# Issuing the per-batch mask load at the end of an iteration of the SP queue instead of at its start

## The chip, the cores and the metric

The kernel runs on one core of a Trainium2 chip. The metric is the device time of one execution in microseconds, the median of the runs shown. The profile comes from one more execution of the same program.

## What is computed

The reference takes x of 16 batches × 256 tokens × 256 features through two blocks, each a cross-attention part and a feed-forward part behind a gate. The part that matters here is the second block's attention, from a context of 512 features with 8 heads of 32:

```
src_trans = (einsum('bsf,of->bso', src, W_src) + b_src) * src_mask[:, :, None]
tgt_trans = (einsum('btf,of->bto', tgt, W_tgt) + b_tgt) * tgt_mask[:, :, None]
k, v = split(src_trans);  q = tgt_trans              # 8 heads of 32
scores = einsum('bthd,bshd->bhts', q, k) / sqrt(32)
scores = where(src_mask == 0, -inf, scores)
attn = softmax(scores, axis=-1)
tgt_update = einsum('bhts,bshd->bthd', attn, v)
x = x + tanh(g) * (einsum('btf,of->bto', concat(tgt, tgt_update), W_out) + b_out)
```

Both masks are the same array, mask_BxS2_fk1, a row of 256 numbers for each batch.

## The kernel before

The program has a hand-written order for each engine and counts semaphores; nothing reorders it. It runs through four stages. A is the first block's attention part, B its feed-forward network, C the second block's attention, D the second feed-forward network. Stage C works batch by batch, 16 of them, in a pipeline: over_batches calls body_c(b, s) once for each batch on PE, ACT, DVE and POOL, with s = b % 2. A body works on three batches at a time. It makes the scores of batch b for the first and the second half of the heads (hg 0 and 1), finishes batch b−1 (its second scoresT, update and out), and prepares batch b+2 (transposes of the context, k, and the transpose of the normalised x), with q and v of batch b+1 in between.

What the prediction's steps touch:

- mask_b is a pair of tiles, 128 × 256, that hold one batch's row of the mask on all partitions. mask_in(b) (line 526) loads it on the SP queue, 128 KB in all, into mask_b[b % 2], once q of batch b−2 and k of batch b−2 have been used. DVE's function biased (line 1990) multiplies by it: it adds the bias to k or q and multiplies by the mask row, in two operations at line 1996. It waits for the load's semaphore c_mask_in. In body b, DVE calls it early for q of batch b+1 and at the very end for k of batch b+2, followed by xnL_c (c_xnT_lo, line 2010). The next body begins with updateL_c (c_upT_lo, line 2015) and maxima_c (c_nmx, line 2029).
- ACT turns the maxima into sums (sums_c, line 1006). PE's scoresT_c (line 1516) of the second half of batch b−1 waits for the sums of batch b, and PE's rows_c (line 1503, a transpose of c_shift) for c_upT_lo of DVE.
- c_stack is a pair of tiles from which scores and scoresT read. The SP queue fills it: stack_c copies the split parts of k and q (c_parts, 12 copies of 128 KB for a batch, 8 first and 4 later, line 555), masks_c copies one row (neg_row, line 563), rows_c copies the shift rows that ACT made (c_rows, line 570). Before the 8 copies stack_c waits for scoresT of batch b−1, which frees the tile, and for POOL's parts of q.
- stream_c(b) (line 536) loads the context of a batch, c_ctx, 512 KB.

All transfers of stage C are issued by the SP queue, in the order of its program, in a loop over b that is called iteration b below. Masks 0 and 1 are loaded ahead of the loop.

Of the kernel before, what the change touches and what calls it, by code (L numbers as in the profile page):

```python
# [27 lines left out]
B, S, D, DC = 16, 256, 256, 512  # L28
# [90 lines left out]
def need(eng, sem, count):  # L119

    if isinstance(count, int) and count <= 0:
        return
    eng.wait_ge(sem, count)
# [49 lines left out]
def build(nc, x, ctx_in, lens, mask, g_xattn, g_ffn, w_in, b_in, g_res, g_init,  # L173
# [7 lines left out]
    with ExitStack() as whole:  # L181
# [247 lines left out]
        def row_on_all(v):  # L429
            return v.partition_broadcast(P)  # L430
# [45 lines left out]
        def turned_rows(t):  # L476

            _, _, f, turned = weight_turns[4 * t]
            rows = 512 // turned[0].shape[2]
            return [part[:, f:f + rows, :].rearrange("p f o -> p (f o)") for part in turned]  # L480
# [9 lines left out]
        def _(sp):  # L490
# [35 lines left out]
            def mask_in(b):  # L526
                need(sp, c_q_ok, b - 1)
                need(sp, c_k_ok, b - 1)
                sp.dma_start(mask_b[b % 2][:], row_on_all(mask[b])).then_inc(c_mask_in[b % 2], 16)
# [6 lines left out]
            def stream_c(b, s):  # L536
                need(sp, c_ctxT_ps, 2 * (b - 1))
                sp.dma_start(c_ctx[s][:], ctx_dram[b]).then_inc(c_ctx_in[s], 16)

            def stack_c(b, s, thirds):  # L540
                if b == 1:
                    sp.wait_ge(b_ok[3], 2 * PAIRS)
                need(sp, c_k_split, 2 * b + 2)
                need(sp, c_qlo_ok, b + 1)
                need(sp, c_sT_ps, 2 * TS * (b - 1))
                if b < 2 and 0 in thirds:
                    sp.wait_ge(s_onerow, 1)
                    sp.dma_start(c_stack[s][MASK_ROW:MASK_ROW + 1 + SHIFTS, :, :, :, :]
                                 .rearrange("p a j g (k t) -> p (a j g k) t", t=P).bitcast(F32),
                                 one_rows[:].unsqueeze(1).to_broadcast([1 + SHIFTS, 2 * QH * DK * TS, P]))\  # L550
                        .then_inc(s_ones, 16)
                for c in thirds:
                    first, step = ((Q_HI, K_HI - Q_HI), (Q_LO, K_HI - Q_LO), (Q_HI, K_LO - Q_HI))[c]
                    for j in range(QH):
                        sp.dma_start(  # L555
                            c_stack[s][c * HD:(c + 1) * HD, :, j, :, :].rearrange("p a g t -> p a (g t)").bitcast(F32),
                            c_parts[j * HD:(j + 1) * HD, first:first + step + 1:step, :, :]
                            .rearrange("p a g t -> p a (g t)").bitcast(F32)).then_inc(c_stack_in, 16)

            def masks_c(b, s):  # L560
                if b < 2:
                    sp.wait_ge(s_ones, 16 * (b + 1))
                sp.dma_start(
                    c_stack[s][MASK_ROW:MASK_ROW + 1, 1, :, :, :].rearrange("p j g t -> p (j g) t").bitcast(F32),
                    neg_row[b:b + 1, :].unsqueeze(1).to_broadcast([1, QH * DK, S])).then_inc(c_stack_in, 16)

            def rows_c(b, s, hg):
                sp.wait_ge(c_rows_ok, 2 * b + hg + 1)
                for tc in range(TS):
                    sp.dma_start(  # L570
                        c_stack[s][MASK_ROW + 1:MASK_ROW + 1 + SHIFTS, 0, :, hg, tc * P:(tc + 1) * P].bitcast(F32),
                        c_rows[hg][tc * SHIFTS * QH:(tc + 1) * SHIFTS * QH, :].bitcast(F32)).then_inc(c_rows_in, 16)
# [5 lines left out]
            masks_c(0, 0)  # L578
            stream_c(2, 0)
            for b in range(B):  # L580
                if b + 2 < B:
                    mask_in(b + 2)
                if b > 0:
                    rows_c(b - 1, 1 - b % 2, 1)
                if b + 1 < B:
                    stack_c(b + 1, 1 - b % 2, (0, 1))
                rows_c(b, b % 2, 0)
                if b + 1 < B:
                    stack_c(b + 1, 1 - b % 2, (2,))
                    masks_c(b + 1, 1 - b % 2)  # L590
                if b + 3 < B:
                    stream_c(b + 3, 1 - b % 2)
            rows_c(B - 1, 1, 1)
# [1625 lines left out]
```

## Time and profile before

| | |
|---|---|
| median of 3 runs (lowest to highest) | 701.16 us (701.14 to 702.12) |
| the profiled execution, its own time | 701.16 us |
| its span, first to last instruction | 698.7 us |
| PE busy | 643.4 us (92%) |
| DVE, ACT, POOL busy | 476.7, 445.2, 217.5 us |
| share of the chain that ended last | PE 28%, SP's queue 12%, ACT 8%, DMA 5%, DVE 4% |
| mean granted clock of PE | 0.983 |

Busy is time in which an engine executes; waits and the issue of transfers are not counted. The chain that ended last is followed back from the last instruction; at each step it goes to what released the instruction. Of the SP queue the timeline shows each issue with its start and length, while the transfer itself lands later. Stage C lies between about 284 and 600 us of the span.

### The profile page before, as it was taken

How to read it: one execution, taken by the hardware profiler on the slowest of the kernel's cores; microseconds unless marked ns; L12 is line 12 of the kernel's file. 1: busy time of each engine (PE TensorE's matmuls, PEld its weight loads, DVE VectorE, ACT ScalarE, POOL GpSimd, SP SyncE). 2: the span in 40 equal slices, each digit the busy share in tenths (PEclk: the TensorE clock that was granted, in tenths of full speed). 3: DMA queues.
4: the chain of work that ended last, by engine and by line, in shares of the span. 5: the costliest groups of instructions: out<-in, count | busy, mean ns of one | idle time of the engine just before them, and what ended most of it. 6: DMA issues, size and time to landing. Idle time of an engine off the chain costs nothing.

```text
span 698.7 us, 12470 instructions
## 1 busy us (share of the span) xinstructions
PE 643.4 (92%) x4101; PEld 459.8 (66%) x4101; DVE 476.7 (68%) x1061; ACT 445.2 (64%) x1188; POOL 217.5 (31%) x313
## 2 busy tenths in 40 slices
PE   5988899999999987889999999999999987899997
PEld 3754555554544446778888888888888865556654
DVE  7873857777767847758887787777777795343522
ACT  7666655435555532668887888788777876546452
POOL 6574424210132302224333353333322320142110
PEclk9999999999999998889999999999999999899999
DMA  8731116401000004334555444444455440001112
GB/s 274 219 116 60 61 31 149 83 1 61 1 0 1 0 1 110 79 95 112 130 132 130 107 114 111 122 106 118 109 131 130 94 93 2 0 1 61 40 52 91
DMA packets 47985, 58.11 MB, mean 83 GB/s; under 512 B 13392, under 2 KB 26546, under 8 KB 47922
## 3 DMA queue, kind: packets, MB, share of 16 engines
q1 hardware_dynamic: 47922, 57.33, 31.1%
q8 instruction: 33, 0.54, 0.3%
q14 instruction: 30, 0.25, 0.1%
HBM read 27.46 MB, written 4.19 MB: 45 GB/s over the span
## 4 chain that ended last, share of the span: by engine, by line
PE 28%; SPq 12%; ACT 8%; DMA 5%; DVE 4%; issue 3%; POOL 0%; DVEq 0%; ACTq 0%
SPq L555 10%; PE bank L1444 6%; ACT c_junk L1006 6%; PE bank L1685 4%; PE bank L1516 4%; DMA c_stack<-neg_row 3%; PE bank L1675 3%; PE bank L1676 2%; PE bank L1493 2%; SPq L570 2%; DMA c_stack<-c_rows 2%; PE bank L1533 2%; DVE c_nmx L2029 2%; PE bank L1544 1%; PE bank L1698 1%
## 5 line engine op out<-in xcount | busy, mean ns | idle before, releaser
L1006 ACT ACTIVATE c_junk<-bank,c_nmx 128x256 bf16<-128x256 f32 x256 | 117.2, 476 | 10.0 <-DVE c_nmx L2029 10.0
L1224 PE MATMUL bank<-b_o,cw 128*128 128x512 f32 x192 | 90.6, 603 | 1.8 <-ACT b_o L865 1.8
L2029 DVE TENSOR_REDUCE c_nmx<-bank 128x4 f32<-128x1024 f32 x64 | 76.3, 1215 | 4.2 <-PE bank L1493 3.9
L841 ACT ACTIVATE b_h<-bank,cb 128x512 f32<-128x512 f32 x48 | 32.9, 687 | 50.9 <-PE bank L1224 50.8
L1123 ACT ACTIVATE d_h<-bank,b_col 128x512 f32<-128x512 f32 x64 | 39.6, 686 | 39.3 <-PE bank L1676 39.3
L1028 ACT ACTIVATE c_pT<-bank 128x1024 f32<-128x1024 f32 x64 | 61.6, 1014 | 4.1 <-PE bank L1516 4.1
L1224 PEld LDWEIGHTS bank<-b_o,cw 128*128 128x128 f32 x192 | 34.2, 190 | 43.4 <-issue 39.7
L1516 PE MATMUL bank<-c_stack 99*128 99x256 f32 x256 | 46.2, 310 | 11.3 <-DMA c_stack<-c_rows 7.2
L1006 ACT ACTIVATION_READ_ACCUMULATOR c_junk<-bank,c_nmx 128x1 f32 x256 | 53.2, 208 | 0.0
L644 POOL TENSOR_SCALAR n_tmp<-n_mv 128x2 f32<-128x2 f32 x16 | 3.7, 230 | 150.8 <-DVE n_mv L1771 150.8
L1516 PEld LDWEIGHTS bank<-c_stack 99*128 99x128 f32 x256 | 35.3, 197 | 21.3 <-DMA c_stack<-c_rows 13.2
L1236 PE MATMUL bank<-b_h,cw 128*128 128x512 f32 x96 | 43.7, 593 | 0.0
L1493 PEld LDWEIGHTS bank<-c_stack 97*128 97x128 f32 x256 | 32.4, 189 | 16.7 <-DMA c_stack<-neg_row 8.0
L1493 PE MATMUL bank<-c_stack 97*128 97x256 f32 x256 | 39.0, 294 | 4.3 <-DMA c_stack<-neg_row 4.2
L1200 PE MATMUL bank<-winT,a_xsT 128*128 128x256 f32 x128 | 35.5, 401 | 2.8 <-ACT a_xsT L820 1.7
L1868 DVE TENSOR_SCALAR b_tt<-b_tt,k_tt,b_kb 128x256 f32<-128x256 f32 x48 | 20.3, 465 | 25.1 <-ACT b_tt L857 25.1
L2035 DVE TENSOR_TENSOR c_fix<-c_inv,c_sum 128x8 f32<-128x8 f32 x32 | 16.8, 526 | 29.8 <-ACT c_inv L1016 29.8
L1533 PE MATMUL bank<-c_pT,c_v 128*32 128x256 f32 x512 | 34.6, 388 | 2.4 <-ACT c_rows L1022 0.8
L1685 PE MATMUL bank<-d_h,u_sb 128*64 128x256 f32 x256 | 32.9, 388 | 0.9 <-ACT d_h L1123 0.9
L847 ACT ACTIVATE b_h<-bank,cb 128x512 f32<-128x512 f32 x24 | 16.5, 688 | 24.8 <-PE bank L1236 24.2
L2073 DVE CAST d_pT<-bank 64x256 fp32r<-64x256 f32 x16 | 6.7, 421 | 37.2 <-PE bank L1582 37.1
L1812 DVE SCALAR_TENSOR_TENSOR x_sb<-bank,gates,x_sb 128x512 f32<-128x512 f32 x16 | 12.0, 747 | 27.2 <-PE bank L1204 27.2
(226 smaller groups left out, 1645.2 us busy)
## 6 DMA issues: line engine op xcount, KB each, us to landing
c_stack<-c_parts SPq DMA_DIRECT2D x192, 128.0 KB
a_ctx<-in_ctx SPq DMA_DIRECT2D x16, 512.0 KB, 3.7
c_ctx<-in_ctx SPq DMA_DIRECT2D x16, 512.0 KB, 3.6
out_x<-x_sb SPq DMA_DIRECT2D x7, 512.0 KB, 2.9
x_sb<-in_x SPq DMA_DIRECT2D x3, 1024.0 KB, 10.4
mask_b<-in_mask_BxS_fk SPq DMA_DIRECT2D x16, 128.0 KB, 3.4
x_sb<-in_x SPq DMA_DIRECT2D x2, 512.0 KB, 6.2
wsrc_raw<-in_L_xattn_W_src SPq DMA_DIRECT2D x1, 1024.0 KB, 6.3
```

The source lines that it names most:

```text
L555: sp.dma_start(c_stack[s][c * HD:(c + 1) * HD, :, j, :, :].rearrange("p a g t -> p a (g t)").bitcast(F32), c_parts[j * HD:(j + 1) * HD, fi ...
L1006: op = nc.scalar.activation(c_junk[:, tc, j, :], scores(tc)[:, j, :], ACT.Exp, bias=c_nmx[hg][:, tc, j:j + 1], accum_out=c_sum[hg][:, tc, ...
L1028: nc.scalar.activation(c_pT[hg][:, :, q * S:(q + 1) * S], scores(q), ACT.Exp).then_inc(c_pT_ok, 1)
L1123: op = nc.scalar.activation(d_h[j % 2][:, e, :], bank[2 * (j % 2) + e][:], ACT.Gelu_apprx_tanh, bias=b1_col[:, 2 * j + e:2 * j + e + 1])
L1224: op = mm(bank[2 * u + h][:], cw1[:, c, h * P:(h + 1) * P], b_o[n % LANES][:, c, :], start=c == 0, stop=c == DK - 1)
L1236: op = mm(bank[4 + u][:], cw2[:, c, :], b_h1[u][:, c, :], start=i == 0, stop=i == DK - 1)
L1444: op = mm(dst, still[a][f], moving[b][f], start=i == 0 and f == 0, stop=i == len(PRODUCTS) - 1 and f == chunks - 1)
L1493: op = mm(scores(tc)[:, j, :], c_stack[s][0:MASK_ROW + 1, 0, j, hg, tc * P:(tc + 1) * P], c_stack[s][0:MASK_ROW + 1, 1, j, hg, :], start=T ...
L1516: op = mm(scores(q)[:, j, :], c_stack[s][rows, 1, j, hg, q * P:(q + 1) * P], c_stack[s][rows, 0, j, hg, :], start=True, stop=True)
L1533: op = mm(bank[6][j * HD:(j + 1) * HD, hg * S:(hg + 1) * S], c_v[s][:, q, h * HD:(h + 1) * HD], c_pT[hg][:, j, q * S:(q + 1) * S], start=q ...
L1685: op = mm(bank[6][half * RANK:(half + 1) * RANK, 0:HALF], u2_sb[:, 2 * j + e, :], d_h[j % 2][:, e, half * HALF:(half + 1) * HALF], start=j ...
L2029: v.tensor_reduce(c_nmx[hg][:, tc, :], scores(tc), AXIS.X, ALU.max, negate=True)\
```

## The change

In the loop of the SP queue mask_in(b + 2) moves from the start of iteration b to its end, between masks_c(b + 1) and stream_c(b + 3). Nothing else changes. Every other engine's program is the same.

```
             for b in range(B):
-                if b + 2 < B:
-                    mask_in(b + 2)
                 if b > 0:
                     rows_c(b - 1, 1 - b % 2, 1)
                 if b + 1 < B:
...
                     stack_c(b + 1, 1 - b % 2, (2,))
                     masks_c(b + 1, 1 - b % 2)
+                if b + 2 < B:
+                    mask_in(b + 2)
                 if b + 3 < B:
                     stream_c(b + 3, 1 - b % 2)
```

Below stands what the SP queue issues from the first c_rows of iteration 0 on, before. The tile's number is the batch modulo 2: mask_b1 is the load of batch 3, and mask_b0, the load of batch 2, was issued at the start of iteration 0, above these rows.

```order
L570 DMA c_stack0<-c_rows0 2x4x128 x2
L555 DMA c_stack1<-c_parts 32x2x512 x4
L563 DMA c_stack1<-neg_row 1x8x256
L538 DMA c_ctx1<-in_ctx_2048 128x2x512
L529 DMA mask_b1<-in_mask_BxS2_fk1 128x256
L570 DMA c_stack0<-c_rows1 2x4x128 x2
```

And the same place with the change; here mask_b0 is the load of batch 2.

```order
L570 DMA c_stack0<-c_rows0 2x4x128 x2
L555 DMA c_stack1<-c_parts 32x2x512 x4
L563 DMA c_stack1<-neg_row 1x8x256
L529 DMA mask_b0<-in_mask_BxS2_fk1 128x256
L538 DMA c_ctx1<-in_ctx_2048 128x2x512
L570 DMA c_stack0<-c_rows1 2x4x128 x2
```

The mask now stands ahead of the context load instead of behind it, and it is the mask of the batch before: each load from batch 2 on is issued nearly one iteration later.

The consumer's side is the same in both programs. This is DVE's order at the end of one body and the start of the next, with the semaphores that each row waits for (c_mask_in1 is the one of the load).

```order
L2045 TENSOR_TENSOR c_shift1<-c_fix1,c_shift1 128x2x4 [waits c_shift_high_ready]
L1996 SCALAR_TENSOR_TENSOR c_kT<-bank,bk_col,mask_b1 128x256 [waits c_k_parts_ready,c_kT_in_psum,c_mask_in1]
L1996 SCALAR_TENSOR_TENSOR c_kT<-bank,bk_col,mask_b1 128x256
L2010 TENSOR_TENSOR c_xnT1_lo<-bank,c_xnT1_hi 128x512 [waits c_xnT_high_ready]
L2015 TENSOR_TENSOR c_upT1_lo<-bank,c_upT1 128x256 [waits c_out_in_psum,c_update_high_ready]
L2029 TENSOR_REDUCE c_nmx0<-bank 128x4 [waits c_scores_in_psum,c_sums_ready]
```

Nothing moved there; the c_kT row waits for the load that moved.

## Rows read from the trace of the kernel before

**Rows 1.** Stretches, us: start:end length, busy of PE, PEld, DVE, ACT, POOL, clock, DMA.

```profile
305.30:557.86 252.56, 242.87 (x2108) 214.18 (x2108) 200.11 (x437) 203.53 (x637) 89.27 (x119) 1.00 0.46 115
```

**Rows 2.** Waits of the SP queue, whole span: total us, times, longest.

```profile
SPq L123 <- PE bank L1516: 48.7, 13, 4.0
```

**Rows 3.** Timeline of the SP queue, one batch: start us, us, operation, count.

```profile
447.57 5.12 SPq L555 DMA_DIRECT2D c_stack<-c_parts  x8
...
456.82 0.73 SPq L563 DMA_DIRECT2D c_stack<-neg_row  x1
457.60 0.44 SPq L538 DMA_DIRECT2D c_ctx<-in_ctx  x1
458.14 0.40 SPq L529 DMA_DIRECT2D mask_b<-in_mask_BxS_fk  x1
...
461.45 1.35 SPq L570 DMA_DIRECT2D c_stack<-c_rows  x2
```

**Rows 4.** Timeline of DVE, the same batch; brackets: idle before, releaser.

```profile
458.47 0.88 DVE L1996 SCALAR_TENSOR_TENSOR c_kT<-bank,bk_col,mask_b 128x256 f32<-128x256 f32 x2 [0.82 <-PE bank L1444]
...
460.29 0.42 DVE L2015 TENSOR_TENSOR c_upT_lo<-bank,c_upT 128x256 fp32r<-128x256 f32 x1
...
460.63 2.35 DVE L2029 TENSOR_REDUCE c_nmx<-bank 128x4 f32<-128x1024 f32 x2
```

**Rows 5.** Timeline of the SP queue, first and last batches of the stretch.

```profile
301.07 0.43 SPq L538 DMA_DIRECT2D c_ctx<-in_ctx  x1
...
311.25 5.58 SPq L555 DMA_DIRECT2D c_stack<-c_parts  x8
...
321.72 0.97 SPq L538 DMA_DIRECT2D c_ctx<-in_ctx  x1
...
544.80 5.13 SPq L555 DMA_DIRECT2D c_stack<-c_parts  x8
...
554.06 0.74 SPq L563 DMA_DIRECT2D c_stack<-neg_row  x1
```

**Rows 6.** Timeline of DVE, maxima at the start of a body.

```profile
305.30 2.35 DVE L2029 TENSOR_REDUCE c_nmx<-bank 128x4 f32<-128x1024 f32 x2
...
538.85 2.35 DVE L2029 TENSOR_REDUCE c_nmx<-bank 128x4 f32<-128x1024 f32 x2
...
557.86 2.35 DVE L2029 TENSOR_REDUCE c_nmx<-bank 128x4 f32<-128x1024 f32 x2
```

**Rows 7.** Lines L529 and L538, whole span: durations in ns, landing in us.

```profile
L529 SPq DMA_DIRECT2D mask_b<-in_mask_BxS_fk x16: 387/406/1271, 120.2 to 536.8; - x16
...
DMA to landing us min/median/max: 3.2/3.4/7.8
...
L538 SPq DMA_DIRECT2D c_ctx<-in_ctx x16: 374/438/1487, 156.9 to 536.3; - x16
...
DMA to landing us min/median/max: 3.3/3.6/4.5
```

**Rows 8.** Stretches of the same batch; the last two columns are DMA share, GB/s.

```profile
458.50:459.50 1.00, 1.00 (x19) 0.49 (x17) 0.88 (x3) 0.59 (x1) 0.08 (x1) 1.00 0.71 129
...
460.50:461.25 0.75, 0.75 (x8) 0.68 (x8) 0.75 (x2) 0.08 (x1) 0.75 (x1) 1.00 0.49 168
```

**Rows 9.** DMA issues, 0 to 40 us: count, KB, median us to landing.

```profile
gw<-in_L_ffn_gc_w SPq DMA_DIRECT2D x1, 32.0 KB, 2.4
```

**Rows 10.** Timeline of PE, the scores of the same batch.

```profile
459.75 1.21 PE L1493 MATMUL bank<-c_stack 97*128 97x256 f32 x8
```

**Rows 11.** Timeline of PE, two waits outside stage C (in brackets).

```profile
55.32 2.84 PE L1224 MATMUL bank<-b_o,cw 128*128 128x512 f32 x6 [1.84 <-ACT b_o L865]
...
257.66 0.53 PE L1444 MATMUL bank<-c_xnT_hi,wtgtT_hi 128*128 128x256 f32 x2 [2.40 <-DVE c_xnT_lo L2010]
```

**Rows 12.** Stretches around these waits; the column before the DMA share is PE's granted clock.

```profile
50.00:60.00 10.00, 7.16 (x26) 3.63 (x27) 6.29 (x18) 6.30 (x18) 7.02 (x12) 1.00 0.17 54
...
258.00:262.00 4.00, 4.00 (x24) 4.00 (x23) 0.88 (x2) 0.00 (x0) 0.61 (x1) 0.58 0.02 4
```

More of the change, by code:

```diff
@@ L580, in _ @@
             for b in range(B):
-                if b + 2 < B:
-                    mask_in(b + 2)
                 if b > 0:
@@ L590, in _ @@
                     masks_c(b + 1, 1 - b % 2)
+                if b + 2 < B:
+                    mask_in(b + 2)
                 if b + 3 < B:
```

## The prediction

> **What bounds the kernel now.** I read the busy shares first, then the idle rows of the SP queue, and then the timeline of one batch of stage C, since the change touches only the SP queue there. From the first moved load that is late to the last, the trace has a stretch of 252.56 us, 13 batches of 19.43 us each, in which PE is busy for 242.87 us [rows 1]. So PE has 0.75 us of idle time per batch, and whatever delays PE by more than that shows in the total. The SP queue is no free-running supplier there: in 13 batches it stands still until PE has finished line L1516, the second scoresT of the batch before [rows 2], and only then issues the 8 copies into c_stack. From there to the end of neg_row's issue it is 10.0 us, nearly all of it issue time [rows 3].
>
> I name four moments of a batch. T is the start of the 8 c_parts copies on SP. S is the moment when SP has issued neg_row and starts the next transfer: c_ctx before, the mask after the change. K is the start of the two DVE operations that write c_kT of batch b+2 (L1996). M is the start of the maxima of batch b+1 (L2029). In the batch shown, T is 447.57, S 457.60 [rows 3], K 458.47 and M 460.63 [rows 4].
>
> **The change, part by part.**
>
> Removed: the mask's issue after c_ctx, ahead of c_rows. One issue takes 0.40 us (458.14), and SP then waits until 461.45 for the c_rows copy [rows 3], so 2.9 us of idle time covered it. Worth nothing. The mask's bytes ahead of c_rows are worth nothing either: they have passed by 461.25, ahead of the issue at 461.45 [rows 3, 8].
>
> Added: the same issue between neg_row and c_ctx. It delays c_ctx by 0.54 us (the step from 457.60 to 458.14), a load with its landing 3.6 us after issue [rows 7], for a batch whose transposes come about 8 us later in the order; nothing is paid for it.
>
> Moved: which mask is loaded there. This is the only term that counts. At S of iteration b the old queue had loaded mask b+2 a whole period before, from the start of iteration b. Now SP first issues it at S of iteration b itself, and DVE wants it at K of body b: c_kT of b+2 is multiplied by it. K minus S is 458.47 − 457.60 = 0.87 us. No load of this size lands so fast. So DVE, which runs in order, waits at c_kT, and behind it stand c_xnT_lo, c_upT_lo and the maxima of the next batch. It happens in the 14 batches whose iteration has b+2 < 16.
>
> What DVE's wait costs. From K to M there is work without slack: 460.63 − 458.47 = 2.16 us [rows 4]. From M to the next T it is 5.95 us in the first of 13 batches (305.30 to 311.25) and 5.95 in the last (538.85 to 544.80), mean of the 13 5.98 [rows 5, 6]: ACT turns the maxima into the sums, PE's scoresT waits for them, and SP for scoresT. From T to S it is 10.47 us in the first (311.25 to 321.72), 10.03 in the one above, and in the last 554.06 + 0.79 − 544.80 = 10.05; mean of the 13 10.32, since SP's issues sometimes go slowly [rows 3, 5]. Now the mask's landing L, counted from S, closes a loop: the period becomes 10.32 + L + 2.16 + 5.98 = 18.46 + L. It repeats itself, since a late M makes T and the next S late by as much. Before, K came from PE's k instead, and the period was 19.43.
>
> How large is L? The trace does not show the mask in that place, so I bound it. The mask's own landing is 3.4 us in the median, 3.2 at least [rows 7], but there it stands 0.54 us behind 512 KB of c_ctx, and now it is ahead of them. That is the slow bound: 3.4. For the fast one: in the second from 458.50 the core's DMAs moved 129 GB/s, that is 129 KB, as many bytes as the mask has, just after an issue at 457.60; the last bytes of the old pair passed before 461.25 while the mask landed at 458.14 + 3.4 = 461.5, hence some 0.3 us for the end. A mask in front would land about 459.8, L = 2.2 [rows 8]. A plain 32 KB load took 2.4 [rows 9]. Against the fast bound stands that c_ctx, from that very place, landed after 3.3 us at best, 3.6 in the median and 4.5 at worst [rows 7], and what held those back would hold a mask too. I take 2.8, the middle, and keep 2.2 and 3.4.
>
> The sum with L = 2.8. The first late batch has S at 301.07 and would have M at 301.07 + 2.8 + 2.16 = 306.03, against 305.30 before [rows 5, 6]: +0.73. Then 13 periods of 21.26 in place of 19.43: 13 × 1.83 = +23.8. Together +24.5. After the last c_kT nothing waits for a mask; the rest keeps its length, late by 24.5. The profiled execution took 701.16 us (span 698.7 and 2.5 around it), which is also the median of the runs, so the forecast is 725.7. With L = 2.2 it is 0.13 + 13 × 1.23 = 16.1, so 717.3; with 3.4 it is 1.33 + 13 × 2.43 = 32.9, so 734.1.
>
> **The rivals.**
>
> A quick landing. If the engines take the mask's 128 KB with nothing before them, L is near the 2.4 us of the 32 KB load [rows 9]: 0.33 + 13 × 1.43 = +18.9, 720.1. For it: the 129 KB that passed in the second from 458.50 [rows 8]. Against it: neg_row and four copies of 128 KB are right ahead in the same queue [rows 3]. The Trainium skill ("DMA: Bandwidth & Descriptors", section "Anatomy of one DMA — SWDGE (gpsimd) path") gives a transfer about 2.0 us fixed and its bytes at 436 GB/s. By that page L would be an estimated 2.3 and the time 718.7; the trace's own mask rows, at 3.2 and more, do not agree so far, though they stand behind c_ctx.
>
> The clock falls as well. PE now stops between the scores of a batch (start 459.75 in the batch shown, 1.21 long, so done at 460.96 [rows 10]) and the c_shift transpose, which needs c_upT_lo, in the old trace done at 460.71. With L = 2.8 that end moves to S + 5.0, about 462.7: a wait of 1.8 us. Where PE stood for 1.84 us the granted clock stayed 1.00 over the ten microseconds around; where it stood for 2.40 us it fell to 1.2 GHz, and 258 to 262 shows a mean of 0.58, which loses 4.0 × 0.42 = 1.7 us of PE's work [rows 11, 12]. If a fall comes in half of the 13 batches and lies on the path, it adds 6.5 × 1.7 = 11: 736.8. For it: the wait recurs each batch and grows with L (2.4 at L = 3.4). Against it: 1.8 is nearer to the gap that left the clock alone.
>
> No slower, since slack absorbs the wait. DVE is busy 200.11 of the 252.56 us, 4.0 idle per batch, more than the 1.9 us by which the mask is late [rows 1]. If those idle moments lay between M and T, DVE and ACT would make up the delay, and the time would be 701 again. It decides at this point: the delay of M must be below the slack between M and T. Against it: M to T is 5.95 us in batch after batch, to a hundredth, in those where DVE waited for nothing before M too, so there is none [rows 5, 6]; DVE's idle time lies elsewhere (it waits for the inverse sums and for k).
>
> The delay is paid once. If S were driven by something that does not get later with M, the mask would be late in the first batch alone, and the time at most 704. [rows 2] speaks against it: SP waits for PE in 13 batches.
>
> **How the numbers follow.** The stall per batch with L from 2.5 to 3.4: 0.62. The quick landing: 0.16. The clock: 0.17. Absorbed: 0.03. Once: 0.02. The time predicted is the first's, 725.7. The range, 717 to 740, takes in the bounds of L and the clock in half of the batches, and leaves out the last two cases and part of the third. Faster by over 0.2% (about what a measurement of this kernel can tell from no change) would need a gain I find nowhere: 0.01. Same: 0.03. Slower: 0.96.
>
> **What would show it.** In the new profile DVE's c_kT should have a new idle row with the mask's load as its releaser, 14 times, some 1.5 to 2.5 us each; the period between the maxima of successive batches 20.9 to 21.9 in place of 19.43; SP's distances M to T (5.98) and T to S (10.3) unchanged; the mask's landing 2.2 to 3.4; PE's busy time unchanged with a wait of some 1.8 us ahead of the c_shift transpose (L1503), and the granted clock at 1.00. Wrong would be: no wait at c_kT, M to T shorter than 5.9 (slack that I missed), a landing outside the bounds, or stretches at half clock in stage C.

## The result, and the profile after

The changed kernel takes 750.6 us in the median (745.9 to 752.9), beside 701.15 before: a ratio of 1.0703 (95% interval 1.0641 to 1.0765), slower by 49.5 us. The forecast was 725.7 and the range ended at 740. The profiled execution of the changed kernel took 742.66 us, with a span of 740.7, so it is a short one of its kind; the sums below are made against it.

The waits of DVE, over the whole span (engine, line, waited for: total us, times, longest), and the two groups of the page that answer to them (busy us and mean ns, then the idle time before the group and its releaser):

```profile
DVE c_kT L1996 <- DMA mask_b<-in_mask_BxS_fk: 56.9, 14, 5.5
```

```profile
L1996 DVE SCALAR_TENSOR_TENSOR c_kT<-bank,bk_col,mask_b 128x256 f32<-128x256 f32 x32 | 14.0, 480 | 62.5 <-DMA mask_b<-in_mask_BxS_fk 56.9
...
L1503 PE MATMUL bank<-ident,c_shift 128*16 128x128 f32 x32 | 8.8, 274 | 36.8 <-DVE c_upT_lo L2015 35.3
```

DVE waits for the mask 14 times, as foretold, though 4.1 us each and not 1.5 to 2.5, and PE waits 35.3 us for c_upT_lo ahead of the c_shift transpose, where it waited 0.5 us before. One batch of the SP queue, from T (334.80) over S (345.61) to the next c_rows, which answers to [rows 3]:

```profile
334.80 5.84 SPq L555 DMA_DIRECT2D c_stack<-c_parts  x8
...
344.76 0.74 SPq L563 DMA_DIRECT2D c_stack<-neg_row  x1
345.61 0.37 SPq L529 DMA_DIRECT2D mask_b<-in_mask_BxS_fk  x1
346.03 0.42 SPq L538 DMA_DIRECT2D c_ctx<-in_ctx  x1
352.01 1.35 SPq L570 DMA_DIRECT2D c_stack<-c_rows  x2
```

DVE in the same batch, which answers to [rows 4]; in brackets the idle time and its releaser:

```profile
349.48 0.88 DVE L1996 SCALAR_TENSOR_TENSOR c_kT<-bank,bk_col,mask_b 128x256 f32<-128x256 f32 x2 [3.90 <-DMA mask_b<-in_mask_BxS_fk]
350.27 0.68 DVE L2010 TENSOR_TENSOR c_xnT_lo<-bank,c_xnT_hi 128x512 fp32r<-128x512 f32 x1
350.87 0.41 DVE L2015 TENSOR_TENSOR c_upT_lo<-bank,c_upT 128x256 fp32r<-128x256 f32 x1
351.20 2.35 DVE L2029 TENSOR_REDUCE c_nmx<-bank 128x4 f32<-128x1024 f32 x2
```

The load is issued at 345.61, and c_kT begins at 349.48, 3.87 us later; M is 1.72 us behind it, at 351.20. Of lines L529 and L538, the landing in us from issue, the mask first, which answer to [rows 7]:

```profile
DMA to landing us min/median/max: 2.9/3.8/6.7
```

```profile
DMA to landing us min/median/max: 3.6/4.5/4.8
```

So the mask, now first, lands not sooner but later than behind c_ctx (3.4), and c_ctx behind it lands after 4.5 instead of 3.6 us. From 0.6 to 2.6 us after the mask's start the queue moves little, although it holds 640 KB (busy time of PE, PEld, DVE, ACT, POOL, then PE's granted clock, DMA share, GB/s):

```profile
346.25:348.25 2.00, 2.00 (x25) 1.39 (x24) 0.00 (x0) 0.96 (x2) 0.00 (x0) 1.00 0.24 57
```

Nearly all of that is the mask, at 57 GB/s. In the kernel before, behind c_ctx, most of the same load passed at 168 GB/s [rows 8].

Last, the stretch between the same two moments as in [rows 1], the four microseconds in which one fall of the clock lies, and PE's timeline ahead of that fall:

```profile
305.26:598.44 293.18, 252.71 (x2106) 225.46 (x2106) 200.21 (x437) 204.43 (x637) 89.20 (x119) 0.95 0.40 100
328.00:332.00 4.00, 4.00 (x22) 4.00 (x23) 3.55 (x6) 3.27 (x14) 2.78 (x5) 0.57 0.01 2
```

```profile
323.90 1.21 PE L1493 MATMUL bank<-c_stack 97*128 97x256 f32 x8 [0.43 <-DMA c_stack<-neg_row]
327.96 0.27 PE L1503 MATMUL bank<-ident,c_shift 128*16 128x128 f32 x1 [2.85 <-DVE c_upT_lo L2015]
```

The 13 periods take 293.18 us, 22.55 each, in place of 252.56. That is 40.6 of the 42.0 us by which the span grew. PE's busy time grew by 9.8 us too, at a mean clock of 0.95: after waits of 2.85 us and the like the granted clock fell to 1.2 GHz for some three microseconds. With stretches of 1 us one finds 9 such falls in the 14 batches. Eight of them lie between M and the next T of one of the 13 periods: in those eight M to T is 7.05 to 7.07 us, in the other five 5.94 or 5.95.

The four distances that the prediction named, as means over the 13 periods of the profiled executions:

| | before | foretold | after |
|---|---|---|---|
| L, from S to c_kT | (no wait) | 2.8 | 3.8 |
| K to M | | 2.16 | 1.72 |
| M to T | 5.98 | 5.98 | 6.63 |
| T to S | 10.32 | 10.32 | 10.42 |
| period | 19.43 | 21.26 | 22.55 |

Two things are open: why the mask's load is slow, and whether the falls of the clock cost time or only stand beside it. Each run below was timed beside the kernel before, which then took 697.6 to 698.5 us in the median and not 701.15. The changed kernel was not timed again, so a run is set against it by the ratio to the kernel before, 1.0703 for the changed kernel; a hundredth is 7 us. Of the run with an eighth of the bytes two of the four executions were slow ones (1035 us at a mean clock of 0.56, and 747.58), so that its median is uncertain and its landing is what counts.

### The profile page after: what moved, and what is told of

Its sections match the earlier page's. It is cut to its first block and busy times, and to the rows that moved or that the text cites. A ratio compares the mean times of both kernels' runs of the same rounds, so it can differ in the third digit from the quotient of the medians.

```text
span 740.7 us, 12470 instructions
## 1 busy us (share of the span) xinstructions
PE 654.5 (88%) x4101; PEld 471.7 (64%) x4101; DVE 476.7 (64%) x1061; ACT 445.9 (60%) x1188; POOL 217.5 (29%) x313
## 5 line engine op out<-in xcount | busy, mean ns | idle before, releaser
L841 ACT ACTIVATE b_h<-bank,cb 128x512 f32<-128x512 f32 x48 | 32.8, 686 | 51.0 <-PE bank L1224 51.0
L1996 DVE SCALAR_TENSOR_TENSOR c_kT<-bank,bk_col,mask_b 128x256 f32<-128x256 f32 x32 | 14.0, 480 | 62.5 <-DMA mask_b<-in_mask_BxS_fk 56.9
L1516 PE MATMUL bank<-c_stack 99*128 99x256 f32 x256 | 44.7, 305 | 10.6 <-DMA c_stack<-c_rows 7.5
L1503 PE MATMUL bank<-ident,c_shift 128*16 128x128 f32 x32 | 8.8, 274 | 36.8 <-DVE c_upT_lo L2015 35.3
L1022 ACT CAST c_rows<-bank 16x128 fp32r<-16x128 f32 x32 | 8.0, 251 | 51.8 <-PE bank L1503 51.8
L741 POOL CAST c_parts<-c_kT 128x512 fp32r<-128x512 f32 x16 | 9.8, 610 | 99.8 <-DVE c_kT L1996 99.8
L1200 PE MATMUL bank<-winT,a_xsT 128*128 128x256 f32 x128 | 35.3, 400 | 2.8 <-ACT a_xsT L820 2.3
```

Of the source, the lines that this page charges most:

```text
L841: nc.scalar.activation(b_h1[u][:, h, :], bank[2 * u + h][:], ACT.Gelu, bias=cb1[:, h:h + 1]).then_inc(b_ok[0], 1)
L1200: mm(dst, a_xsT[b % 2][:, c, k * P:(k + 1) * P], winT[:, c, :], start=c == 0, stop=False)
L1516: op = mm(scores(q)[:, j, :], c_stack[s][rows, 1, j, hg, q * P:(q + 1) * P], c_stack[s][rows, 0, j, hg, :], start=True, stop=True)
```

## The experiments

**The place, or the lateness.** The mask is issued in the same place, but one batch earlier.

```
+            mask_in(2)
             for b in range(B):
...
-                if b + 2 < B:
-                    mask_in(b + 2)
+                if b + 3 < B:
+                    mask_in(b + 3)
```

> Same place in the SP queue (between neg_row and c_ctx) with the same 128 KB, but iteration b loads the mask of batch b+3 in place of b+2; mask 2 is loaded ahead of the loop. If the whole loss is that the load comes late for c_kT, the idle rows of c_kT behind the mask's load vanish, the period returns to 19.4 us and the time to 698 to 704. If the place itself costs (the mask ahead of c_ctx in the queue, SP's issue time), the period stays above 20 and the time above 712.

698.84 us, a ratio of 1.0001 (0.9978 to 1.0023), period 19.44. The place costs nothing, although the mask lands after 3.9 us there and c_ctx after 4.7; the whole loss comes from the load being late for c_kT, with what follows from that.

**The clock.** PE is given spare work where it waits; FILL is 16.

```
                 if not first:
+                    filler(b)
                     rows_c(b - 1, 1)
...
+            def filler(b):
+                need(pe, c_x3, b - 1)
+                for i in range(FILL):
+                    mm(bank[7][:, 0:S], wsrcT[0][:, i % FK, 0:P], wsrcT[0][:, i % FK, 0:S], start=True, stop=True)
```

> The changed kernel, with 16 spare matmuls of 128x256 (about 1.9 us) on PE in each body between the scores and the c_shift transpose, where PE waits 2.35 us on average; their result in bank 7 is overwritten. If the falls of the granted clock after that wait are a part of the loss, the clock stays at 1.00 in stage C, the distance from the maxima to the c_parts copies returns from 6.6 to 5.95 us in all batches, and the time falls from 750.6 to 736 to 742. If the clock is harmless, because ACT and not PE sets that distance, the time stays at 748 to 753, or rises by what the filler takes of PE's time.

734.45 us (1.0528, 1.0479 to 1.0576): more work, and by the ratios 12 us less than the changed kernel. The stretch between the same moments, and the filler with the wait that is left:

```profile
304.25:591.55 287.30, 269.36 (x2321) 239.70 (x2319) 198.43 (x437) 203.34 (x637) 89.20 (x119) 1.00 0.41 102
```

```profile
345.99 2.08 PE L1590 MATMUL bank<-wsrcT_hi 128*128 128x256 f32 x16
349.28 0.27 PE L1504 MATMUL bank<-ident,c_shift 128*16 128x128 f32 x1 [1.21 <-DVE c_upT_lo L2022]
```

The clock stays at 1.00, M to T is 6.03 us in the mean where it was 6.63, and the mask's landing is no shorter (3.9). The period is 22.10 in place of 22.55. So the falls were on the path. The four timed executions of the changed kernel have a mean clock between 0.963 and 0.948 and times from 745.9 to 752.9, the lower clock with the longer time; with the filler all four lie within 733.2 to 736.6.

**Half the filler.** The same with 8 matmuls.

> As the run with the PE filler, with 8 spare matmuls (about 1 us) in place of 16: some 1.3 us of PE's wait of 2.35 us stay. If the clock falls only after a wait of PE that is long enough (none fell after waits of 1.5 us or less), 8 do as well as 16: the distance from the maxima to the copies is 6.0 us and the time 731 to 739. If the loss goes with the length of the wait, or the filler helps in another way, half the filler gives half the gain: 741 to 746.

737.85 us (1.0548, 1.0503 to 1.0593). The time lies with the first expectation, the profile between the two: 5 falls are left, after waits of 1.84 to 2.37 us, M to T is 6.44, and the period 22.33, halfway between the kernel with 16 matmuls and the one with none. Shorter waits make the falls fewer. Whether half the spare work brings half of the gain or most of it, these intervals do not tell. The expectation's remark that no fall came after a wait of 1.5 us or less is wrong for the runs below: one came after two waits of 0.95 and 0.50 us, one after two of 0.75 and 1.42.

**Behind c_ctx instead of ahead of it.** `mask_in(b + 2)` goes below `stream_c(b + 3, 1 - b % 2)`.

> The changed kernel with the mask issued behind c_ctx instead of ahead of it, for the same batch b+2, some 0.5 us later. If the mask ahead of c_ctx gains nothing from being first because both are served together, it lands 3.8 to 3.9 us after the start of the first of the two issues, as now, and the time is 746 to 754. If being first does count, as the prediction assumed, the landing counted from there grows by the 0.5 us of issue and the wait for c_ctx's bytes, and the time is 757 to 765.

753.92 us (1.0799), the upper end of the first expectation, though the landing misses it: the mask lands 3.6 us after its own issue, and c_kT begins 4.1 us after S in the median and 4.3 in the mean, against 3.8 when the mask goes first. M to T is 7.05 in the mean, so the clock falls in nearly every batch. Being first in the queue was worth the half microsecond of c_ctx's issue. The wait for c_ctx's 512 KB, which the prediction expected to save on top, was not saved.

**3 us earlier.** The issue goes ahead of the last four c_parts copies.

```
                 rows_c(b, b % 2, 0)
+                if b + 2 < B:
+                    mask_in(b + 2)
                 if b + 1 < B:
                     stack_c(b + 1, 1 - b % 2, (2,))
                     masks_c(b + 1, 1 - b % 2)
```

> The same mask (b+2) in iteration b, but issued ahead of the last 4 c_parts copies, some 3.4 us earlier than in the changed kernel. If only lateness counts, the load lands 3.8 us later, within about 0.5 us of the moment at which DVE wants it: a wait at c_kT of 0 to 0.4 us, PE's wait too short for the clock to fall, period 19.4 to 19.9, time 701 to 708. If a mask load in front of the copies slows these and neg_row, PE's wait for neg_row grows and the time is 708 to 715.

710.92 us (1.0195, 1.015 to 1.024), period 20.35. DVE's wait for the mask is gone; it waits for PE again. What is left of the loss is the second expectation. PE's waits of that run:

```profile
PE bank L1493 <- DMA c_stack<-neg_row: 12.4, 14, 2.1
```

They were 4.2 us before the change. The mask's issue and its load now stand in front of the copies that the scores need; which of the two holds them up was not tried.

**0.8 us earlier.** The issue goes between the last c_parts copies and neg_row.

> The changed kernel with the mask issued ahead of neg_row instead of behind it, 0.79 us earlier. The loop that the prediction closes has a slope of one: each 0.79 us less in each of 13 periods gives 10.3 us less, so 738 to 742, and some 3 to 7 less again where the shorter waits of PE spare a fall of the clock, in all 732 to 742. If the landing were set by something else than its own issue (the c_parts copies ahead of it), the mask would land at the same moment and the time stays at 746 to 753.

720.07 us (1.0323), beyond the better end of what was expected. The period fell by 1.6 us, to 20.96: T to the mask's issue is 0.8 shorter, as the loop says, the landing 3.43 in place of 3.77, and M to T 6.18 in place of 6.63, since PE's longest wait is 2.4 us and 2 falls are left. By the ratios the 0.8 us were worth 27 us and not 10. In the profiled executions 1.6 us per period are gained, and they divide into the 0.8 of the earlier issue, 0.34 of the quicker landing and 0.45 of the clock. Why the load lands sooner there was not tried.

**No c_ctx behind the mask.** stream_c(b + 3) goes ahead of the last four c_parts copies; the mask stays behind neg_row.

> The changed kernel with c_ctx issued ahead of the last 4 c_parts copies, so that the mask has nothing behind it, as in the last of its 14 batches, where it landed after 2.97 us. If the c_ctx load behind the mask shares the engines with it and holds it up, the mask lands after 2.9 to 3.2 us; with S some 0.45 us later the period falls by 0.2 to 0.4 and the time is 741 to 748. If c_ctx behind it does not matter, it lands after 3.8 as before and the time is 753 to 762.

745.41 us (1.0667, 1.0616 to 1.0717). The landing of the mask:

```profile
DMA to landing us min/median/max: 2.9/3.1/6.8
```

From S to c_kT it is 3.13 us in the mean, so some 0.64 of the 3.77 come with the c_ctx load behind it. The last mask of the changed kernel, which has no c_ctx behind it, agrees with 2.94. A load can be slowed by what is issued after it. The time does not show this gain. The period did not fall by 0.2 to 0.4, as expected, but rose to 22.91: c_ctx ahead of the copies made T to S 11.4 us in place of 10.4. That the time lies within the first expectation is luck.

**Another source.** What is read is changed, at the same place, size and shape.

```
-                sp.dma_start(mask_b[b % 2][:], row_on_all(mask[b])).then_inc(c_mask_in[b % 2], 16)
+                sp.dma_start(mask_b[b % 2][:], x_dram[b][:, 0, :]).then_inc(c_mask_in[b % 2], 16)
```

> The changed kernel, but what is loaded into mask_b are 128 different rows of x (1 KB each, 128 KB in all) in place of one row of the mask read 128 times; it changes what is computed, the multiplication by the mask is by numbers of x. If reading one row over and over is what makes the load slow, it lands within 2.4 to 2.9 us in place of 3.8, c_ctx behind it lands sooner too (3.6 in place of 4.5), and the time falls from 750.6 to 725 to 738. If the slow part is the place in the queue or the load on the engines, nothing changes: 3.6 to 3.9 us and 746 to 753.

712.1 us (1.0198, 1.0152 to 1.0243), better than the better expectation. The load's row (durations in ns) and its landing:

```profile
L529 SPq DMA_DIRECT2D mask_b<-in_x x16: 362/374/1256, 119.0 to 566.0; - x16
```

```profile
DMA to landing us min/median/max: 2.0/2.1/6.6
```

128 different rows of 1 KB land in 2.1 us where one row read 128 times takes 3.8, and c_ctx behind them lands in 3.4 again. DVE's wait is short, PE's ahead of the transpose at most 1.5, and in the 13 periods the mean clock is 0.99 with one fall. By the ratios some 35 of the 49 us are gone. The 13.6 us that remain are the loop with a landing of 2.23 us: its period is 20.48, and 13 × (20.48 − 19.43) = 13.7.

**An eighth of the bytes.** From batch 2 on only the first 32 columns of the row are loaded, `mask_b[b % 2][:, 0:32]` from `row_on_all(mask[b, 0:32])`.

> The changed kernel, but from batch 2 on only the first 32 of 256 columns of the mask are loaded, 16 KB instead of 128; the rest of the tile stays that of batches 0 and 1. If the landing is mostly a fixed delay plus the wait for what is ahead in the queue, it stays at 3.3 us or more and the time at 743 or more. If the mask's own 128 reads of 1 KB make it long, it lands after 2.2 to 2.6 us and the time is 722 to 735.

745.06 us (1.0665, 1.0597 to 1.0733), and the landing nearly stays:

```profile
DMA to landing us min/median/max: 3.0/3.5/6.9
```

16 KB read from one place are nearly as slow as 128 KB. The numbers are those of the first expectation, but its reason, a fixed delay and the wait for what is ahead, is ruled out by the 2.1 us of the run with 128 rows. That leaves the number of reads that meet in one place, not the bytes. One rival stands: reads of 128 bytes could be slow by themselves, for 128 of them from distinct rows were not tried.

**Eight reads of each row.** From batch 2 on the source is the whole mask array, 16 rows, each for 8 partitions: `mask.unsqueeze(1).to_broadcast([B, P // B, S])`.

> The changed kernel, but from batch 2 on mask_b is filled from all 16 rows of the mask, each read 8 times (the same 128 reads of 1 KB), so the mask is that of other batches. With one row read 128 times the load landed after 3.8 us, with 128 rows after 2.2. If what slows it is how many reads meet at one address, it lands after 2.1 to 2.5 us and the time is 708 to 720. If any repeated row is slow, however few times, or the small array as such (16 KB in one place), it lands after 3 us or more and the time is 730 to 750.

719.35 us (1.0283), as the first expectation has it, and the landing:

```profile
DMA to landing us min/median/max: 2.3/2.5/5.8
```

The same small array read at 16 places is most of the way to the fast load, so neither the array nor x as the source makes the difference. Its landing up to c_kT is 2.60 in the mean against 2.23 with 128 rows; eight readers of a row may still cost a little.

**The kernel before with 128 rows.** The same change of source as above, made in the kernel before.

> The kernel before the change, with 128 different rows of x in place of the mask's one row (the multiplication by the mask is by numbers of x). There DVE never waits for the load. If the repeated row costs only by its own lateness, nothing changes: 695 to 701. If it also holds up the c_ctx load or the c_rows copy behind it so that PE waits for them, the time falls to 685 to 694.

698.84 us, ratio 1.0005 (0.9978 to 1.0032). The load's landing, which was 3.2/3.4/7.8 with the one row:

```profile
DMA to landing us min/median/max: 3.1/3.3/5.2
```

Here the load has 18 us or more until c_kT needs it, so its landing costs nothing. And behind c_ctx 128 distinct rows land hardly sooner than one row read 128 times: in that place the difference does not show.

**An attempt to gain.** In the kernel before, masks_c(b + 1) goes directly behind the first eight copies.

> The kernel before the change with the small neg_row copy ahead of the last 4 c_parts copies and of c_rows instead of behind them. In the trace of before PE waits 4.2 us for neg_row's landing and its weight loads 8.0. If neg_row is slow because it is one row behind 512 KB in the same queue, these waits shrink and the time falls by 2 to 6 us, to 692 to 696. If the scores wait for the last copy in any case, whichever it is, the time stays at 696 to 700; and as c_rows goes 0.8 us later, it could rise by as much in each batch, to 705 to 710.

705.3 us (1.0101, 1.0063 to 1.014), slower by 1%. The last alternative of the expectation holds, at half a microsecond per batch: c_rows now stands behind neg_row's issue, PE's waits for c_rows grow from 7.2 to 17.9 us, more than its waits for neg_row (4.2 before) gave back, and the period is 19.92. No run beat the kernel before.

## Why the prediction was wrong

**The place of the loss: right.** c_kT waits for the mask 14 times, the wait is carried to the maxima, to T and to the next S, and it repeats. The run with the issue one batch earlier shows that nothing else in the change costs. T to S (10.42 for 10.32) held, and so did the idea of a loop with the period T to S + L + K to M + M to T; these four terms add up to the measured 22.55.

**The step that failed: the size of L.** The prediction took 2.8 us between a fast bound of 2.2 and a slow one of 3.4; measured were 3.8. What failed is the working of the slow bound. It read the 3.4 us of the old place as the load's own time and a wait for c_ctx's 512 KB, so that without the wait it could only be less. But behind c_ctx distinct rows land after 3.3 us and the repeated row after 3.4: in that place it hardly matters what the load reads, and its row says almost nothing of what 128 reads of one row cost elsewhere. Ahead of c_ctx it matters: 3.8 us, where distinct rows take 2.1, and still 3.1 with no c_ctx behind. The fast bound of 2.2 is what a load of that size takes with distinct rows (2.1); it was worked out from c_ctx's bytes, whose rows are all different (129 KB in the microsecond, not the second, from 458.50). This term is worth (3.77 − 2.8) × 13 = +12.6 us against the forecast.

The Trainium skill ("DMA: Bandwidth & Descriptors", section "Anatomy of one DMA — SWDGE (gpsimd) path") gives 2.0 us fixed and the bytes at 436 GB/s for a transfer issued by GpSimd, an estimated 2.3 us for 128 KB. This load is issued by SP; from distinct rows it comes near that with 2.1, from the repeated one it does not, with 3.8.

**The rival of the clock: it happened.** It stood at a chance of 0.17 beside a wait of 1.8 us. (By its own figures, 462.7 − 460.96, that wait was 1.7.) With L = 3.8 the waits were 2.4 to 3.1 us in most batches, and the prediction's own remark (2.4 at L = 3.4) says where that leads. In the profiled execution 8 falls at about 1.1 us each lengthen M to T by 0.65 in the mean of the 13 periods: 13 × 0.65 = +8.5. By the ratios the filler wins 12 us. The rival's price of 1.7 us for a fall was too high, its count of 6.5 too low. The two errors are not independent, since the clock's part follows from L, as the run with 128 rows shows: with L = 2.23, M to T is 6.08.

**K to M: too long, by 0.44.** The 2.16 us were called work without slack, but held small gaps. With the mask last, c_xnT_hi and c_upT are ready when DVE gets there, so DVE runs through without gaps in 1.72 us: 13 × −0.44 = −5.7.

**The ledger** of the profiled execution: 24.5 foretold, + 12.6 for L, + 8.5 for M to T, − 5.7 for K to M, + 1.3 for T to S, make 41.2, against 41.5 measured (742.66 − 701.16). The match is closer than the terms deserve. The first late M came no later than before and not 0.7 later, since stage C began 1.2 us earlier in that execution. After the last M the program took 142.2 us and not 140.8, so the rest did not keep its length, and the time outside the span was 0.5 shorter. These nearly cancel. The median lies 8 us above this execution, at a mean clock of 0.955 for 0.961. By an estimate, 0.006 of 747 us is 4.5 us of full clock, under three falls of 1.7, and at 1.1 us each they explain 3 of the 8; the rest has no trace and stays open.

**The other rivals.** The quick landing was wrong (3.8, not 2.4). Absorption was wrong: M to T never fell below 5.94. Paid once was wrong: the wait recurs in all 14 batches.

**The signs.** It foretold a wait at c_kT of 1.5 to 2.5 us. Its own rows give more even for L = 2.8: the 0.82 us for which DVE was idle there already, and 1.9 on top. Measured were 4.1. The landing of 3.8 outside the bounds and the half clock in stage C are two of the signs that it named for being wrong.

**The range** ended at 740 since it was built on L up to 3.4 and the clock in half of the batches, each by itself; that one brings the other was left out.

## What to carry to other kernels

A load whose issue is moved from ahead of need to the moment of need costs its full landing time in every period, if its issue depends on the work that it delays. Do not take the landing of the same load in another place of the queue as an upper bound: the wait for what stood ahead of it may have covered slow reads, and here the load took longer ahead of the 512 KB of c_ctx than behind them. When a new wait falls on PE, look at once at how long PE stands and what the clock did after waits of that length elsewhere in the trace, for the two add up.

## What the runs showed of the hardware

- Many reads of one place can be slow. Behind neg_row and ahead of c_ctx, 128 reads of 1 KB landed in 2.1 us from 128 rows, in 2.5 from 16 rows, and in 3.8 from one row; 128 reads of 128 bytes from one place in 3.5. The load behind them on the same queue is held up too: c_ctx landed in 3.4 us behind distinct rows, in 4.5 behind the repeated one. When the mask stands behind c_ctx, one row and 128 rows differ by 0.1 us (3.4 and 3.3). What in the memory or the engines makes it so was not tried.
- The load of one row is slowed by one issued after it: the mask landed in 3.1 us with no c_ctx behind it, in 3.8 with it. Whether c_ctx also slows the load of distinct rows was not tried.
- The granted clock of PE fell to 1.2 GHz for about three microseconds after waits of 2.0 to 3.1 us inside otherwise dense work, but not after each: in the changed kernel one of 3.02 us and one of 2.45 went by without a fall, and no fall followed its waits of 1.1 and 1.72 us. In other runs it fell after shorter ones: after 1.47 us in the run with 16 rows, and after 1.27 and 1.54 us within four microseconds in the run with c_ctx ahead of the copies. So the length of one wait does not decide alone.
